# Attention in f16 with V as the loaded operand and a second pass of scores, and the expert weights split during attention

## The chip, the cores and the metric

The kernel runs on one core of a Trainium2 chip. The time is device time in microseconds (us) of one execution. The engines are PE (TensorE), DVE (VectorE), ACT (ScalarE), POOL (GpSimd) and SP (SyncE, which here only issues transfers). Each runs its own list of instructions in order; they meet only through semaphores.

## The reference

A layer of cross attention, and behind it a layer of eight experts of which each token uses two.

```python
# x: (4, 1024, 256); ctx: (4, 154, 256); 16 heads of 16
h = layernorm(x)
q, k, v = h @ Wq.T + bq, ctx @ Wk.T + bk, ctx @ Wv.T + bv      # split into heads
attn = softmax(q k^T / sqrt(16))
x = x + (attn v) @ Wo.T + bo
n = layernorm(x)
probs = softmax(n @ router_w + router_b)                       # 8 experts
comb = the two largest probs, 0 elsewhere
x = x + sum_e comb[:, e] * (gelu(n @ up[e].T) @ down[e].T)     # 256 -> 1024 -> 256
```

## The kernel before

There are 4096 tokens in 32 tiles of 128, eight tiles to a batch. The kernel has four stages.

**Start.** Keys and values of all four batches are projected. The keys stand in f32 in `KB`, one masked copy for each head, so that one product of 128 rows gives several heads side by side. The values are split into three bf16 parts and sorted into 20 chunks of 128 (head, key) rows by products with a matrix of picks (`pick_values`); each batch's values are placed in `Vcur` by transfers (`put_values`).

**Attention**, in steps (`tick`) that every engine walks through in the same order. Step n makes the scores of tile n, turns and weighs tile n-1, and finishes tile n-2 (output projection, residual, second norm). Two steps are a pair. For a tile, PE computes six groups of scores in f32 (`scores`, 128 queries x 462 or 308 columns), DVE takes each head's extreme (`take_max`), ACT the exponentials, head by head with that extreme as bias (`expo`, into `SX`, queries on partitions). PE turns the 20 chunks of `SX` by f32 transposes (`turn_probs`), ACT and DVE split what comes out into two f16 parts (`take_hi`, `take_lo`), and PE weighs the values with these parts as the loaded operand and V as the moving one: 20 chunks x 5 products of 34 columns (`weigh`). `normalise` divides by the sums. In `bank_uses` the order of the shared PSUM banks TR and PJ is counted out; all waits refer to it. Once a batch is through, DVE finds each token's experts (`route`, 24 dependent steps) and POOL writes the (token, weight) rows into a list in DRAM by indirect transfers (`scatter`, 16 to a batch, a gate instruction ahead of each 4).

**Between.** The expert weights must be split into two f16 parts each (64 pieces of 512 columns, eight to an expert). In attention POOL does 32 of them alone (`take_piece`, three instructions each). The other 32 are done behind attention in eight halves of an expert (`load_half`, `first_part` on ACT, `second_part` on DVE), while POOL scatters the last batch's lists and DVE makes the table of blocks.

**Experts.** 71 blocks of 128 tokens are gathered, put through their expert and added to the output. This stage's code is the same in both kernels.

## Time and profile before

| | us |
|---|---|
| median of 3 runs | 952.18 (949.88 to 955.45) |
| profiled execution | 955.27, of which the span of its instructions is 953.4 |
| start of the span to the first scores | 41.1 |
| first scores to the last tile's normalise | 439.4 |
| from there to the first expert product | 65.9 |
| expert stage | 407.0 |
| busy: PE, DVE, ACT, POOL | 87%, 57%, 56%, 49% |

The span is what the instructions cover; 1.87 us of the execution lie around it. PE is the busiest engine in both long stages, and the slices of the profile show a trough of some 60 us between them. In that trough the chain of waits runs over POOL's indirect transfers.

### The profile page before, as it was taken

Reading aid. Unit: us, or ns where it says so; the run is one execution under the profiler, and the core shown is the slowest. Engines: PE = TensorE matmul, PEld = TensorE weight load, DVE = VectorE, ACT = ScalarE, POOL = GpSimd, SP = SyncE. Lnnn points to the kernel's source line nnn. Section 1 sums busy time; section 2 is a strip of 40 time slices with the busy share of each in tenths; the row PEclk is TensorE's granted clock in tenths of the full one; section 3 lists DMA queues with packets and bytes.
Section 4 is the critical chain, followed back from the end, with each engine's and each line's share of the span. In section 5 each row is a group of like instructions: output and inputs, shape, how many; then the busy total and the mean of one; then the engine's idle time right before and its main releaser. Section 6 shows DMA issues by size and latency. Waiting matters only on the chain.

```text
span 953.4 us, 25994 instructions
## 1 busy us (share of the span) xinstructions
PE 825.2 (87%) x7630; PEld 591.7 (62%) x7631; DVE 546.3 (57%) x1295; ACT 533.7 (56%) x1243; POOL 470.3 (49%) x601
## 2 busy tenths in 40 slices
PE   6799999988988889988930199999999999999995
PEld 4577777666766667766710056666676666666663
DVE  5677777767758677787657144444444444444441
ACT  4587777666766667756633154554554454554551
POOL 1013343455523665427648535565565566655542
PEclk9899999989999999999965599999999999999998
DMA  4012222122221333211246179988889898899994
GB/s 148 23 51 63 67 75 75 46 64 48 76 67 46 63 58 92 58 46 49 58 163 220 29 113 145 143 140 137 131 153 143 143 142 144 139 142 141 154 130 54
DMA packets 205489, 94.81 MB, mean 99 GB/s; under 512 B 169024, under 2 KB 197568, under 8 KB 204384
## 3 DMA queue, kind: packets, MB, share of 16 engines
q1 hardware_dynamic: 189648, 75.71, 39.0%
q0 software_dynamic: 15760, 18.05, 13.0%
q8 instruction: 48, 0.79, 0.4%
q14 instruction: 33, 0.27, 0.1%
HBM read 37.28 MB, written 18.03 MB: 58 GB/s over the span
## 4 chain that ended last, share of the span: by engine, by line
PE 36%; DMA 8%; POOL 4%; issue 3%; DVE 2%; ACT 1%; SPq 0%; POOLq 0%; DVEq 0%; ACTq 0%
PE banks L881 16%; PE banks L895 15%; DMA out_dram<-lo,ids 5%; POOL list_dram L539 3%; DMA out_dram<-hi,ids 2%; PE banks L869 1%; PE banks L699 1%; POOL gate L515 1%; PE banks L729 1%; PE banks L745 1%; DVE n L1167 1%; PE banks L712 1%; DMA list_dram<-ent,pos 0%; DMA lst<-list_dram 0%; ACT hi L960 0%
## 5 line engine op out<-in xcount | busy, mean ns | idle before, releaser
L881 PE MATMUL banks<-W,lo 128*128 x852 | 197.7, 382 | 5.4 <-issue 3.8
L950 ACT ACTIVATE SX<-banks,mx 128x154 f32<-128x154 f32 x512 | 163.8, 392 | 68.7 <-DVE mx L1128 68.4
L895 PE MATMUL banks<-W,SX 128*128 x1704 | 197.8, 273 | 1.4 <-DVE lo L1406 1.3
L1399 DVE SCALAR_TENSOR_TENSOR vp<-SX,vp 128x512 f16<-128x512 f32 x142 | 98.5, 693 | 165.9 <-ACT vp L1081 163.9
L895 PEld LDWEIGHTS banks<-W,SX 128*128 128x128 f16 x1704 | 166.3, 98 | 36.7 <-issue 3.0
L699 PE MATMUL banks<-W 128*128 (+2 forms) x384 | 173.7, 543 | 5.0 <-issue 3.2
L515 POOL TENSOR_TENSOR gate<-gate 128x1 f32<-128x1 f32 x158 | 81.8, 518 | 145.7 <-DMA out_dram<-lo,ids 43.5
L881 PEld LDWEIGHTS banks<-W,lo 128*128 128x128 f16 x852 | 83.8, 98 | 93.7 <-issue 11.4
L1137 DVE TENSOR_TENSOR lo<-banks,hi 128x512 f16<-128x512 f32 x160 | 109.8, 687 | 41.8 <-ACT hi L960 40.9
L1128 DVE TENSOR_REDUCE mx<-banks 128x3 f32<-128x462 f32 (+1 forms) x192 | 110.6, 576 | 40.0 <-PE banks L699 37.6
L960 ACT ACTIVATE hi<-banks 128x512 f16<-128x512 f32 x160 | 96.0, 601 | 53.0 <-PE banks L712 50.2
L1077 ACT ACTIVATE SX<-banks 128x512 f32<-128x512 f32 x142 | 84.8, 597 | 72.0 <-PE banks L881 69.2
L712 PEld LDWEIGHTS banks<-cst,SX 128*128 128x128 f32 x640 | 80.8, 143 | 55.7 <-issue 44.3
L729 PE MATMUL banks<-vp,hi 128*128 128x34 bf16 (+1 forms) x1920 | 97.3, 178 | 20.2 <-DVE attn L1146 20.2
L729 PEld LDWEIGHTS banks<-vp,hi 128*128 128x128 f16 x1920 | 94.4, 96 | 26.7 <-issue 24.3
L614 POOL DMA_INDIRECT out_dram<-lo,ids x54 | 86.6, 1604 | 32.9 <-issue 30.6
L1069 ACT ACTIVATE lo<-banks 128x256 f16<-128x256 f32 x71 | 27.2, 384 | 130.4 <-PE banks L869 128.8
L712 PE MATMUL banks<-cst,SX 128*128 128x128 f32 x640 | 97.5, 276 | 2.0 <-DVE lo L1137 2.0
L1081 ACT ACTIVATE vp<-SX 128x512 f16<-128x512 f32 x142 | 89.4, 629 | 6.2
L729 PE MATMUL banks<-vp,lo 128*128 128x34 bf16 (+1 forms) x1280 | 92.7, 177 | 0.0
L539 POOL DMA_INDIRECT list_dram<-ent,pos x64 | 71.8, 1122 | 17.1 <-issue 16.7
L604 POOL DMA_INDIRECT hi<-n_dram,idg x71 | 73.5, 1035 | 11.2 <-issue 9.9
(133 smaller groups left out, 1011.6 us busy)
## 6 DMA issues: line engine op xcount, KB each, us to landing
W<-experts_dram SPq DMA_DIRECT2D x32, 256.0 KB
SX<-experts_dram SPq DMA_DIRECT2D x6, 1024.0 KB, 6.5
xt<-x_dram SPq DMA_DIRECT2D x16, 256.0 KB
xr<-x_dram SPq DMA_DIRECT2D x32, 128.0 KB, 2.8
out_dram<-x SPq DMA_DIRECT2D x32, 128.0 KB
n_dram<-n SPq DMA_DIRECT2D x32, 128.0 KB
SX<-vp SPq DMA_TRANSPOSE x142
vp<-experts_dram SPq DMA_DIRECT2D x2, 1024.0 KB, 8.6
```

Of the source, the lines that this page charges most:

```text
L515: nc.gpsimd.tensor_tensor(gate[:, 1:2], gate[:, 0:1], gate[:, 0:1], ALU.add).then_inc(gate_step, 1)
L539: pool.indirect_dma_start(out=list_dram, out_offset=bass.IndirectOffsetOnAxis(ap=pos[:, k, t:t + 1], axis=0), in_=ent[:, t, k, :], in_offs ...
L699: mm(SC[g % SLOTS][:, 0:w * SK], qT[:, c, par, :], KB[:, bass.ds((p // BATCH_PAIRS) * COLS + (c * HALF + h * SK), w * SK)], start=True, st ...
L712: last = nc.tensor.transpose(PT[(par + j) % 2][:, c * P:(c + 1) * P], SX[:, par, (4 * j + c) * P:(4 * j + c + 1) * P], ident)
L729: last = mm(O[:, h0 * VH:h0 * VH + w], probs[:, c * P:(c + 1) * P], Vcur[:, at:at + w], start=c == 0 and n == 0, stop=c == CHUNKS - 1 and ...
L881: last = mm(UP[par][u], xgT[:, par, xa, c, :], W16[:, bass.ds(v + (at + wa * PIECE), PIECE)], start=c == 0 and n == 0, stop=c == DC - 1 an ...
L895: last = mm(Y[:, 0:D], hT[slot][:, k // 4, ha, k % 4], W16[:, bass.ds(v + (at + wa * PIECE), D)], start=k == 0 and n == 0, stop=k == F // ...
L950: last = A(SX[:, par, head * SK:(head + 1) * SK], SC[g % SLOTS][:, h * SK:(h + 1) * SK], ACT.Exp, bias=mx[:, head:head + 1], scale=-1.0)
L960: A(hi[:, j * 4 * P:(j + 1) * 4 * P], PT[(par + j) % 2], ACT.Copy).then_inc(hi_done, 1)
L1128: V.tensor_reduce(mx[:, h:h + w], SC[g % SLOTS][:, 0:w * SK].rearrange("p (h k) -> p h k", k=SK), AX.X, ALU.min).then_inc(s_max, 1)
L1137: V.tensor_tensor(lo[:, at], PT[(par + j) % 2], hi[:, at], ALU.subtract).then_inc(pt_empty, 1)
L1399: V.scalar_tensor_tensor(hN[slot][:, u, 1], hh[:, par, u * 512:(u + 1) * 512], H_SCALE, hN[slot][:, u, 0], ALU.mult, ALU.subtract).then_in ...
```

## The change

Nearly all of the code ahead of the expert stage is written anew.

- **Queries and keys** are split into two f16 parts (`take_q`, `take_q_rest`, `take_keys`, `keys_rest`) and packed for two heads at a time (a duo) into 96 rows: first part against first, second query part against first key part, first against second. The packing is done by transfers: keys once at the start, 24 of them on the queues of SP and ACT (`place_keys`), queries for each pair of tiles, 12 of them on SP's queue (`pack`).
- **Scores** are eight f16 products of 308 columns (one to a duo), of which only the largest value of each head is taken. Rows 96 to 127 of the packed queries then receive these maxima, split into two f16 parts, turned by one product (`split_max`, `turn_max`) and placed by one ACT instruction of 32 partitions x 1024 columns (`place_max`); the keys' rows 96 to 127 hold constants that subtract them.
- **Shifted scores** are computed a second time, now with keys on the output partitions (`shifted_scores`: 16 products of 128 keys x 128 queries and 8 of 64 keys), so the exponentials come out already turned: five ACT instructions of 128x512 a tile.
- **Weighing** (`weigh`) loads V (f32, 34 columns) and moves the exponentials in f32, 128 columns: 24 products a tile, written by turns to partitions 0 to 33 and 64 to 97 of the bank O. The result is head by query and has to be copied (`take_weighed`) and turned back (`turn_weighed`, four f32 transposes) before `normalise`.
- The f32 transposes of `SX`, the split of the probabilities, the picks of values and the values' transfers are gone. Both norms are applied by ACT instead of DVE; POOL makes one or two more small instructions for each. The logits come out as tokens x experts, without a turn.
- **Expert pieces**: 60 of 64 are split in attention, two a step, first part on ACT, second part by turns on POOL and DVE; four are left for the step that finishes the last tile. Keys and values of a batch lie in the place of the pieces that overwrite them once that batch is weighed.
- **Scatter** has a gate ahead of each two transfers; in attention it is spread over the steps, one unit of two a step. All loops over tiles are written out.

On PE, a stretch of one step of attention before (a step has more such rows, in the same pattern; W is the memory of keys and experts, vp the current values):

```order
L699 MATMUL banks<-W 128x308
L699 MATMUL banks<-W 128x462
L712 MATMUL banks<-cst,SX 128x128 x4
L729 MATMUL banks<-vp,hi 128x34 x3
L729 MATMUL banks<-vp,lo 128x34 x2
```

The second half of an odd step now (area holds the packed queries, W the packed keys and V, cst the identity):

```order
L647 MATMUL banks<-W,area 128x308
L671 MATMUL banks<-area,W 128x128 x4
L647 MATMUL banks<-W,area 128x308
L712 MATMUL banks<-wo_sb,atT 128x256 x2
L647 MATMUL banks<-W,area 128x308
L683 MATMUL banks<-SX,W 34x128 x4
L671 MATMUL banks<-area,W 64x128 x8
L683 MATMUL banks<-SX,W 34x128 x4
L656 MATMUL banks<-ident,mh 64x128
L683 MATMUL banks<-SX,W 34x128 x8
```

Scores (L647), shifted scores (L671) and weighing (L683) now alternate within a step, and the turn of the maxima (L656) stands ahead of the last run of weighing.

On SP, whose list is only transfers, a pair's share in attention before:

```order
L394 DMA out_dram<-x 128x256
L395 DMA n_dram<-n 128x256
L416 DMA W<-experts_dram 128x512
L386 DMA xr<-x_dram 128x256
```

and now, at an odd step:

```order
L371 DMA xr<-x_dram 128x256
L392 DMA area<-area 32x2x256 x8
L395 DMA area<-area 32x2x256 x4
L379 DMA out_dram<-x 128x256
L380 DMA n_dram<-n 128x256
L351 DMA xt<-x_dram 128x2x256
L400 DMA lo<-experts_dram 128x512 x2
```

The twelve transfers of the next pair's queries stand between the load of a residual and the stores of a finished tile.

The diff, cut to what the prediction speaks of:

```diff
+            def pack(p):
+                if not pair_there(p):
+                    return
+                to = QP[p % 2].rearrange("p (c a) k -> p c a k", c=DC)
+                sp.wait_ge(q_hi, p + 1)
+                if p > 1:
+                    sp.wait_ge(st_full, TURNS * 2 * (p - 1))
+                for a in range(4):
+                    for r in (0, 2):
+                        sp.dma_start(to[r * 32:(r + 1) * 32, :, a, :], qh[a * 32:(a + 1) * 32]).then_inc(packed[p % 2], 16)
+                sp.wait_ge(pj_empty, PJ_USE[p, "q"] + 1)
+                for a in range(4):
+                    sp.dma_start(to[32:64, :, a, :], ql[a * 32:(a + 1) * 32]).then_inc(packed[p % 2], 16)
...
+            def scatter(b, t):
+                if t == 0:
+                    pool.wait_ge(scattered, 16)
+                    pool.wait_ge(rt_step, ROUTE_STEPS * (b + 1) + 1)
+                gate_op(b * UNITS + t)
+                for k in range(2):
+                    pool.indirect_dma_start(
+                        out=list_dram, out_offset=bass.IndirectOffsetOnAxis(ap=pos[:, k, t:t + 1], axis=0),
+                        in_=ent[:, t, k, :], in_offset=None).then_inc(scattered, 16)
+            def second_piece(i):
+                pool.wait_ge(piece_hi, i + 1)
                 first, second = piece_parts(i)
+                G.tensor_scalar(early_piece[i % SLOTS], early_piece[i % SLOTS], W_SCALE, None, ALU.mult).then_inc(piece_up, 1)
+                pool.wait_ge(piece_up, i // 2 + 1)
+                G.tensor_tensor(second, early_piece[i % SLOTS], first, ALU.subtract).then_inc(piece_lo[0], 1)
...
+            def scores(n, j):
                 if not tile_there(n):
                     return
-                c, h, w = GROUPS[g]
-                if n is not 0 or g >= SLOTS:
-                    pe.wait_ge(exp_done, 6 * n + g - 2)
-                mm(SC[g % SLOTS][:, 0:w * SK], qT[:, c, par, :],
-                   KB[:, bass.ds((p // BATCH_PAIRS) * COLS + (c * HALF + h * SK), w * SK)],
+                p, par = divmod(n, 2)
+                if j == 0 and par == 0:
+                    pe.wait_ge(packed[p % 2], 16 * 12 * (p // 2 + 1))
+                if DUOS * n + j > 1:
+                    pe.wait_ge(s_max, DUOS * n + j - 1)
+                mm(SC[j % 2][:, 0:DUO], QP[p % 2][0:PACK, j, par * P:(par + 1) * P], keys_of(n // BATCH_TILES, j)[0:PACK],
                    start=True, stop=True).then_inc(s_full, 1)
...
+            def turn_max(n):
+                if not tile_there(n):
+                    return
+                pe.wait_ge(m_parts, 2 * n + 2)
+                if n > 0:
+                    pe.wait_ge(m_rows, n)
+                mm(MT[0:SIDE, 0:P], mh[:], ident16[:], start=True, stop=True).then_inc(m_full, 1)
+            def shifted_scores(k, g):
+                p, par = divmod(k, 2)
+                turn = TURNS * k + g
+                if g == 0:
+                    pe.wait_ge(m_rows, k + 1)
+                if turn > 1:
+                    pe.wait_ge(exp_done, turn - 1)
                 for c in range(4):
+                    for quad, s, _, key, n, row in chunk(4 * g + c):
+                        last = mm(ST[turn % 2][row:row + n, c * P:(c + 1) * P], keys_of(k // BATCH_TILES, 2 * quad + s)[:, key:key + n],
+                                  QP[p % 2][:, 2 * quad + s, par * P:(par + 1) * P], start=True, stop=True)
+                last.then_inc(st_full, 1)
...
+            def weigh(k, g):
+                pe.wait_ge(exp_done, TURNS * k + g + 1)
+                if g == 0 and k > 0:
                     pe.wait_ge(attn_done, k)
-                for c in range(4 * j, 4 * j + 4):
-                    h0 = P * c // SK
-                    w = VH if h0 == H - 1 else 2 * VH
-                    for n, (probs, part) in enumerate(((hi, 0), (hi, 1), (hi, 2), (lo, 0), (lo, 1))):
-                        at = c * VCOLS + part * 2 * VH
-                        last = mm(O[:, h0 * VH:h0 * VH + w], probs[:, c * P:(c + 1) * P],
-                                  Vcur[:, at:at + w], start=c == 0 and n == 0,
-                                  stop=c == CHUNKS - 1 and n == 4, skip_group_check=True)
+                for i in range(4 * g, 4 * g + 4):
+                    for quad, s, kind, _, _, _ in chunk(i):
+                        last = mm(O[s * SIDE:s * SIDE + 2 * VH, quad * P:(quad + 1) * P],
+                                  values_of(k // BATCH_TILES, quad)[:, s, kind].rearrange("p s v -> p (s v)"), SX[:, k % 2, i * P:(i + 1) * P],
+                                  start=quad == 0 and kind == 0, stop=quad == QUADS - 1 and kind == KINDS - 1, skip_group_check=True)
                 last.then_inc(pv_done, 1)
...
+            def turn_weighed(m):
+                if not tile_there(m):
+                    return
+                pe.wait_ge(o_taken, m + 1)
+                for quad in range(QUADS):
+                    last = nc.tensor.transpose(O[:, quad * P:(quad + 1) * P], OS[:, quad * P:(quad + 1) * P], ident)
+                last.then_inc(o_turned, 1)
...
+            def tick(n):
+                p, par = divmod(n, 2)
                 k, m = n - 1, n - 2
+                more = par == 0 and pair_there(p + 1)
+                late = par == 0 and pair_there(p - 2)
+                coming = par == 1 and pair_there(p + 2)
+                scores(n, 0)
+                scores(n, 1)
+                shifted_scores(k, 0)
+                shifted_scores(k, 1)
+                turn_weighed(m)
+                if more:
+                    project_q(p + 1, 0)
+                scores(n, 2)
+                shifted_scores(k, 2)
+                if more:
+                    project_q(p + 1, 1)
+                scores(n, 3)
+                weigh(k, 0)
+                weigh(k, 1)
+                scores(n, 4)
+                turn_attn(m)
+                if par == 0 and (p, "count") in PJ_USE:
+                    count_experts((p - 2) // BATCH_PAIRS - 1)
+                scores(n, 5)
+                shifted_scores(k, 3)
+                scores(n, 6)
+                project_out(m)
+                scores(n, 7)
+                weigh(k, 2)
+                shifted_scores(k, 4)
+                if late:
+                    turn_n2(p - 2)
+                weigh(k, 3)
+                turn_max(n)
+                weigh(k, 4)
+                if late:
+                    logits(p - 2)
+                if coming:
+                    turn_x(p + 2)
...
+            def expo(k, g):
+                if not tile_there(k):
+                    return
+                turn = TURNS * k + g
+                act.wait_ge(st_full, turn + 1)
+                if k > 1:
+                    act.wait_ge(pv_done, TURNS * (k - 2) + g + 1)
+                A(SX[:, k % 2, g * 4 * P:(g + 1) * 4 * P], ST[turn % 2], ACT.Exp, scale=HD ** -0.5).then_inc(exp_done, 1)
+            def take_weighed(m):
+                if not tile_there(m):
+                    return
+                act.wait_ge(pv_done, TURNS * (m + 1))
+                if m > 0:
+                    act.wait_ge(o_turned, m)
+                A(OS[:], O, ACT.Copy).then_inc(o_taken, 1)
+            def place_max(n):
+                p, par = divmod(n, 2)
+                act.wait_ge(m_full, n + 1)
+                A(QP[p % 2][PACK:P, :, par * P:(par + 1) * P], MT[0:2 * H, 0:P].unsqueeze(1).broadcast_to([2 * H, DUOS, P]),
+                  ACT.Copy).then_inc(m_rows, 1)
...
+            def first_piece(i):
+                if i >= OWN * PIECES:
+                    act.wait_ge(pv_done, TURNS * BATCH_TILES * ((i - OWN * PIECES) // LATE + 1))
+                act.wait_ge(piece_in[i % SLOTS], 16 * (i // SLOTS + 1))
+                A(piece_parts(i)[0], early_piece[i % SLOTS], ACT.Copy, scale=W_SCALE).then_inc(piece_hi, 1)
...
+            def split_max(n):
+                if not tile_there(n):
+                    return
+                dve.wait_ge(s_max, DUOS * (n + 1))
+                if n > 0:
+                    dve.wait_ge(m_full, n)
+                V.tensor_scalar(mh[:, 0:H], mx[:], 1 / M_SCALE, None, ALU.mult).then_inc(m_parts, 1)
+                dve.wait_ge(m_parts, 2 * n + 1)
+                V.scalar_tensor_tensor(mh[:, H:2 * H], mx[:], 1 / M_SCALE, mh[:, 0:H], ALU.mult, ALU.subtract).then_inc(m_parts, 1)
```

## Rows read from the trace of the kernel before

**Rows 1.** The page: PE's busy tenths in 40 slices of 23.8 us.

```profile
PE   6799999988988889988930199999999999999995
```

**Rows 2.** Windows: length, busy us of each engine (instructions), granted clock, DMA share, GB/s.

```profile
100.00:150.00 50.00, 47.97 (x570) 36.01 (x569) 36.94 (x84) 35.47 (x102) 19.74 (x28) 1.00 0.22 66
200.00:250.00 50.00, 45.35 (x514) 33.85 (x512) 32.89 (x73) 32.36 (x93) 34.46 (x46) 0.97 0.25 52
...
600.00:700.00 100.00, 98.68 (x689) 67.72 (x688) 43.91 (x109) 50.80 (x91) 58.48 (x72) 1.00 0.91 141
```

**Rows 3.** PE's turn of attn: duration min/median/max, first and last start.

```profile
L738 PE MATMUL banks<-cst,attn x64: 272/306/456, 62.1 to 481.1; 128*128 128x128 f32 x64
```

**Rows 4.** The same, 55 to 150 us only.

```profile
L738 PE MATMUL banks<-cst,attn x14: 272/290/308, 62.1 to 138.5; 128*128 128x128 f32 x14
```

**Rows 5.** The chain of waits, two stretches: start, length, what.

```profile
453.09 0.48 PE banks L753 x4
453.57 0.78 PE banks L699 x2
454.35 0.86 PE banks L745 x4
455.21 0.44 PE banks L712 x4
455.65 0.49 PE banks L729 x20
456.15 0.61 PE banks L699 x2
456.76 0.96 PE banks L760 x4
...
557.49 2.62 PE banks L895 x24
560.33 2.59 PE banks L881 x12
```

**Rows 6.** Groups by line and form: busy us, mean ns, idle before, releaser.

```profile
L960 ACT ACTIVATE hi<-banks 128x512 f16<-128x512 f32 x160 | 96.0, 601 | 53.0 <-PE banks L712 50.2
...
L1391 DVE SCALAR_TENSOR_TENSOR lo<-banks,lo 128x256 f16<-128x256 f32 x71 | 30.1, 424 | 6.7 <-ACT lo L1069 3.3
L1128 DVE TENSOR_REDUCE mx<-banks 128x2 f32<-128x308 f32 x64 | 29.7, 464 | 0.3
L556 POOL TENSOR_TENSOR W<-W 128x512 f32 x24 | 27.7, 1155 | 4.4 <-POOL W L554 4.4
...
L965 ACT ACTIVATE atT<-banks 128x256 f32<-128x256 f32 x32 | 12.4, 387 | 2.9 <-PE banks L738 2.9
```

**Rows 7.** Timeline of the stretch between: start, us, what, idle before.

```profile
499.21 2.30 POOL L515 TENSOR_TENSOR gate<-gate 128x1 f32<-128x1 f32 x1 [10.36 <-DVE tok L1271]
...
501.67 2.89 POOL L539 DMA_INDIRECT list_dram<-ent,pos  x1 [0.16 <-POOL gate L515]
...
531.33 0.96 POOL L539 DMA_INDIRECT list_dram<-ent,pos  x1 [0.30 <-issue]
535.65 7.71 SPq L473 DMA_DIRECT2D lst<-list_dram  x8
...
546.39 4.88 PE L881 MATMUL banks<-W,lo 128*128 x12 [0.32 <-issue]
```

**Rows 8.** Timeline of the start.

```profile
0.93 0.17 DVE L1278 MEMSET ones<- 128x128 bf16 x1 [0.93 <-PEq L1483]
1.05 0.07 DVE L1279 MEMSET cnt<- 128x8 f32 x1
...
41.07 2.31 PE L699 MATMUL banks<-W 128*128 128x462 f32 x6 [0.86 <-ACT W L1046]
```

**Rows 9.** Transfers from SBUF to SBUF on SP's queue: issue ns, and landing.

```profile
L403 SPq DMA_DIRECT2D vp<-W x20: 464/486/750, 40.9 to 380.1; - x20
...
DMA to landing us min/median/max: 1.9/2.3/3.0
```

More of the change, by code:

```diff
@@ L595, in _ @@
+            for t in range(T8):
+                scatter(B - 1, t)
             pool.wait_ge(n2_stored, 16 * (TILES + 2))
             pool.wait_ge(x2_stored, 16 * (TILES + 2))
-            pool.wait_ge(pv_done, TURNS * TILES)
+            for last in (E * PIECES - LATE - 2, E * PIECES - 1):
+                pool.wait_ge(*second_parts_done(last))
             def gather(t, j, count):
@@ L825, in _ @@
+                if coming:
+                    turn_x(p + 2)
+            pe.wait_ge(wk_in, 16)
+            pe.wait_ge(ctx_in, 32)
+            for f in range(DC):
+                keys(f)
+            pe.wait_ge(cst_in_s, 16)
+            turn_x(0)
+            pe.wait_ge(wv_in, 48)
+            pe.wait_ge(init_done, 5)
+            for f in range(2):
+                mm(O[:, f * D:(f + 1) * D], one_row[:], bv_row[:], start=True, stop=True)
             values(0)
-            values(1)
-            pe.wait_ge(cst_in_s, 16)
@@ L1065, in take_xgT @@
+            for n in range(TICKS + 2):
+                tick(n)
             def take_xgT(t, par):
@@ L1121, in take_max, with take_q_rest @@
-            def take_max(n, g):
+            def take_q_rest(p):
+                dve.wait_ge(q_hi, p + 1)
+                if p > 0:
+                    dve.wait_ge(packed[(p - 1) % 2], 16 * 12 * ((p - 1) // 2 + 1))
+                for f in range(DC):
+                    last = V.scalar_tensor_tensor(ql[:, f, :], PJ[:, f * 2 * P:(f + 1) * 2 * P], bq_sb[:, f:f + 1], qh[:, f, :],
+                                                  ALU.add, ALU.subtract)
+                last.then_inc(pj_empty, 1)
@@ L1343, in _ @@
+            ln1_aggr(1)
+            dve.wait_ge(wv_in, 48)
+            dve.wait_ge(v_zero, 7)
+            for b in range(B):
+                take_values(b)
+            dve.wait_ge(wts_in, 64)
+            for n in range(TICKS + 2):
+                tick(n)
+            route(B - 1, 4, count=PJ_USE[PAIRS + 2, "count"])
             steps = 0
```

1078 lines of the change are left out of this document (451 added, 627 removed).

## The prediction

> **What bounds the kernel now.** The page's slices come first [rows 1]: PE is busy at eight or nine tenths in slices 2 to 18 (attention) and from slice 24 on (experts), with a trough between. The windows show how different the long stages are [rows 2]: from 600 to 700 us PE works 98.7 of 100, so that stage is PE's streaming and the change leaves it alone; in attention PE works 48.0 of 50 in a quiet stretch and 45.4 of 50 where lists are scattered, all at a granted clock of 0.97 to 1.00, and DVE and ACT follow with some 70%. The turn of `attn`, once a tile, is the metronome [rows 3, 4]: seven tiles from 62.1 to 138.5 are 12.73 us a tile, all 32 from 62.1 to 481.1 are 13.52. The difference, 31 x 0.79 = 24 us, is routing, 8 us for each of three batches.
>
> In the trough the end is set by POOL [rows 7]: gate at 499.21, last list transfer at 531.33, lists loaded from 535.65, first expert product at 546.39. Most single transfers took 0.96 + 0.30 of issue, as the last did, but one took 2.89 and the first gate 2.30, while DVE split the halves of experts.
>
> **PE's work for one tile.** Prices come from the chain [rows 5]. An f32 product streams at four cycles a column: four records of 256 columns (two products) are 0.86. An f16 product streams at one: 24 of 256 columns are 2.62, 12 of 512 are 2.59, so 128 columns cost 0.056 and 308 cost 0.131.
>
> Before: scores 4 x 0.78 + 2 x 0.61 = 4.3; five groups of transposes at 0.44 = 2.2; weighing 5 x 0.49 = 2.5; output projection 0.86; turn of `attn` 0.2; half a pair's query projection 0.86, two turns 0.48 and logits 0.48. Sum 11.9 of the 12.73.
>
> After: scores 8 x 0.131 = 1.05; shifted scores 24 x 0.056 = 1.34; turn of the maxima 0.06; four turns of `OS` 0.44; turn of `attn`, both projections and the turns as before, 2.4; logits about 0.1. Without weighing 5.4. Weighing is 24 f32 products of 128 columns, 0.215 each: 5.2 if they run one behind the other. No row shows two products at once. [...] I take 2.6 to 3.5: below about 3.5 the exact value decides little, because other engines then set the step (next part). So PE's sum is 8 to 9, against 10.6 one behind the other.
>
> [...]
>
> **The pace of a pair.** Handovers are 0.2 each (0.16 stood between gate and transfer [rows 7]). ACT's 128x512 is 0.60, 256 columns 0.39, so 0.84 ns a column; DVE's maximum of 308 columns 0.46, its 256-column ops 0.42 [rows 6]. `place_max`, 1024 columns, is 0.60 + 512 x 0.84 ns = 1.03. Busy sums for a step: ACT 5 exponentials 3.0, `OS` 0.6, `place_max` 1.03, two pieces 1.2, `atT` and norms 1.2, half of query split and two turns 1.0: 8.0. DVE 8 x 0.46 + normalise 0.7 + residual with its sums 1.2 + piece 0.7 + (even only) sums 1.3 and `take_q_rest` 0.85: 8.4 even, 6.6 odd, with waits nearer 9.5 and 7.5. POOL a piece in two instructions of about 1.1 [rows 6], residual, six small ones and in routed steps two transfers: 5 to 8. SP: 23 issues a pair at 0.35 to 0.49.
>
> Even step, from its first scores: ACT copies `xnT` and `OS`, PE turns `OS` at 1.6 to 2.05, normalise ends at 3.05; DVE then does sums, two maxima, the query rest (which waits for PE's projection) and the fifth maximum, to 6.7; PE's seventh score waits for it, about 1.4 us; then projection 0.86, weighing and shifted scores 0.9, turn 0.24, weighing 1.4, logits: 11.3. Odd step: the first weighing waits for normalise until 2.65, the last for the fifth exponential, about 0.5; end at 9.2. Mean 10.25, with 0.15 for drains not covered: 10.4 a tile. Routing adds to DVE 24 dependent steps of a quarter us; I take 6 us a batch (3 to 10), under the 8 of now, since the scatter is spread.
>
> **The sum**, against the profiled 955.27 (span 953.4 and 1.87 around it):
> - Start to the first turn of `attn`: 62.1 before, with first scores at 41.1 [rows 8]. The picks of values (80 products and their copies, 10 us) go. New are clearing 9856 f16 columns on DVE (0.1 us for 120 columns [rows 8]: 8.2 us, to 9.3), 24 key transfers on two queues at 0.49 (12 each, 6 us, landing 2.3 [rows 9]), 12 query transfers, and four POOL copies of 2464 columns, with no row: 2.1 us each at DVE's memset rate, 5.6 at POOL's 1155 ns for 512 [rows 6]. Chain: keys out at 13, split at 16, placed at 22, queries packed at 31; POOL free at 23 to 37. First scores at 33 (30 to 44). The first step is paced by maxima (5 us), the next by PE: first turn at 51.5.
> - 31 tiles x 10.4 = 322, routing 18, the last steps without scores -2: to 390.
> - To the gate: 18.1 before, 17 now (no turn of logits; the four last pieces hide behind the chain): 407.
> - Scatter: 535.65 - 499.21 = 36.4 before. Now 15 x 1.26 + 8 gates at 0.36 = 21.8 to the last transfer instead of 32.1, then the same 4.3: 26.1, to 433.
> - List loads to first product 10.7 and experts 407.0, unchanged: 851. With 1.87: 852.7, and 850 against the median (952.18/955.27).
>
> Splitting 28 more pieces in attention costs ACT 0.6 and DVE or POOL 0.7 to 2.2 a piece beside PE; as a saving in the trough it is worth only the 10 us of POOL's slow transfers, since POOL's chain sets the trough's end.
>
> **Rivals.**
> 1. One behind the other: weighing 5.2, PE's sum 10.6, waits of some 1.2 a step: 11.9 a tile, routing 12. 51.5 + 369 + 12 - 2 + 461 = 891, 893 with the frame, 890 by the median. For it: every row of the trace shows PE's products one after another [rows 5]. [...] Chance 0.30.
> 2. Queries packed late, which is the way to slower than before. The 12 transfers start when DVE's sums of an even step are through (9.7) and must land before the next even step: 12 x 0.49 + 2.3 = 8.2, or 12 x 0.75 + 3.0 = 12 by the longest [rows 9], against 10.8 until then. At the median it is hidden; at the longest a pair grows by 1.2 (870 in all). Slower than before needs a mean pace of 13.52 + 21.7/31 = 14.2, a pair of 28.4, that is 1.4 us for each transfer. At that the time is 955 and up. Chance 0.04.
> 3. Step n's scores and step n-1's weighing overlap better than in my hand chain: pace 9.3, limited by ACT's 8.0 and handovers, 816. Chance 0.07.
> 4. The step is not faster at all (maxima and shifted scores wait on each other across steps, pace 13.5, and the start takes back the trough's gain): 945 to 955. Chance 0.03.
>
> **Chances and range.** The forecast with its bounds (pace 9.8 to 11.2, start 30 to 44, routing 9 to 30) is 828 to 882 and has 0.56. With rival 1 it spans 828 to 905, 8 in 10 or more. A measurement of this kernel tells about 0.5% from no change. Faster by more 0.94, within 0.02, slower by more 0.04.
>
> **What would show it.** The period of the turn of `attn` near 10.4 in quiet stretches. PE's weighing: eight products (16 records) in some 0.9 us if two run at once, 1.7 if not. PE's idle before scores ended by DVE's maxima, and before weighing by `attn`. List transfers in the trough all near 0.96. SP's packed queries landing ahead of the even step. A period of 11.9 with 5 us of weighing is rival 1; PE waiting for SP's transfers at even steps is rival 2; first scores later than 41 mean that POOL's copies or the clearing were mis-sized.

## The result and the profile after

The changed kernel takes 851.69 us (median of 4 runs, 846.88 to 858.82), the kernel before 953.82 on the same chip (949.88 to 956.85): a ratio of 0.894, with a 95% interval of 0.886 to 0.902. The forecast was 850, in a range of 828 to 905. The profiled execution took 858.82, with a span of 857.0; it is the slowest of the four. The first column below was forecast against the profiled execution of before, so it is to be compared with this one. The ratios of this document leave out an execution that took over 1.5% longer than the fastest of its kernel: one of a2's, and the profiled one of c2.

| event, us from the start of the span | forecast | measured |
|---|---|---|
| first scores | 33 | 34.1 |
| first turn of `attn` | 51.5 | 58.5 |
| last turn of `attn` | 390 | 389.3 |
| gate of the last batch's scatter | 407 | 411.2 |
| lists loaded from | 433 | 437.2 |
| first expert product | 444 | 448.5 |
| end of the span | 851 | 857.0 |

The page's slices of the changed kernel (PE's busy tenths and granted clock, slices of 21.4 us), against [rows 1]:

```profile
PE   6798999799888898893019999899999999999994
PEclk9689999989999999996559999999999999999998
```

Attention ends in slice 18 of shorter slices. Beside the trough PE's clock is low in slice 1, lower than before (28.5 to 35.3 us in the kernel before, 24.9 to 38.5 and 41.9 to 48.7 now), and it dips in between.

Windows of the changed kernel (length, busy us of PE, PEld, DVE, ACT, POOL, granted clock, DMA share, GB/s), against [rows 2]:

```profile
100.00:150.00 50.00, 45.86 (x514) 36.15 (x515) 35.36 (x104) 35.91 (x68) 27.55 (x42) 1.00 0.41 124
...
170.00:178.00 8.00, 7.97 (x54) 6.42 (x51) 2.40 (x7) 2.94 (x6) 4.55 (x7) 0.50 0.21 52
600.00:700.00 100.00, 99.81 (x693) 68.07 (x691) 44.38 (x112) 51.39 (x92) 58.20 (x74) 1.00 0.91 145
```

In a quiet stretch PE is busy 45.9 of 50 where it was 48.0, ACT is as busy as before, DVE by 1.6 us less, POOL by 8 us more. The expert stage is the same. The second row is a stretch of attention in which PE never rests and yet gets half its clock; it is explained below.

PE's turn of `attn`, whole attention and then six quiet periods (duration, first and last start), against [rows 3, 4]:

```profile
L703 PE MATMUL banks<-cst,attn x64: 270/274/421, 58.5 to 389.3; 128*128 128x128 f32 x64
...
L703 PE MATMUL banks<-cst,attn x14: 270/272/275, 78.4 to 139.5; 128*128 128x128 f32 x14
```

Quiet: (139.5 - 78.4 - 0.1) / 6 = 10.17 us a tile (two records a tile, the second 0.1 behind the first) where it was 12.73. All: 330.8 / 31 = 10.67. So 31 x 0.5 = 16 us beyond the quiet pace are routing and its consequences, where it was 24.

An odd step of PE in that stretch (start, length, what), against [rows 5]:

```profile
107.30 1.07 PE L683 MATMUL banks<-SX,W 128*34 128x128 f32 x16 [0.42 <-DVE attn L1100]
108.30 0.30 PE L647 MATMUL banks<-W,area 96*128 96x308 f16 x1
...
109.32 1.11 PE L712 MATMUL banks<-wo_sb,atT 128*128 128x256 f32 x4
110.27 0.30 PE L647 MATMUL banks<-W,area 96*128 96x308 f16 x1
110.49 0.63 PE L683 MATMUL banks<-SX,W 128*34 128x128 f32 x8
110.96 0.39 PE L671 MATMUL banks<-area,W 128*64 128x128 f16 x8
```

Weighing shows two records to a product: eight products are 1.07, four 0.63. The difference, 0.44 for four, is 0.11 each, half of the 0.215 that 128 f32 columns cost one behind the other. Rows start before the one ahead has ended (the last 0.2 of a row lies beside the next), so what a row costs is the distance to the next start. Summed like that over six quiet tiles (waits left out), PE spends a tile: weighing 2.94, shifted scores 1.45, scores 1.33, query projection 0.89, output projection 0.92, turns of `OS` 0.47, logits 0.46, other turns 0.89. The sum is 9.35, and 0.82 of waits makes the period of 10.17.

The trough, against [rows 7]:

```profile
411.20 0.37 POOL L480 TENSOR_TENSOR gate<-gate 128x1 f32<-128x1 f32 x1 [5.20 <-issue]
411.86 0.99 POOL L512 DMA_INDIRECT list_dram<-ent,pos  x1 [0.29 <-issue]
413.15 0.96 POOL L512 DMA_INDIRECT list_dram<-ent,pos  x1 [0.30 <-issue]
...
431.63 0.96 POOL L512 DMA_INDIRECT list_dram<-ent,pos  x1 [0.30 <-issue]
```

All sixteen transfers are 0.96 to 0.99; gate to list load is 26.0 us where it was 36.4 and was forecast as 26.1.

### The profile page after: what moved, and what is told of

The parts are those of the page before. It is cut to its first block, busy times and chain, and to the rows that moved or that the text cites. A ratio compares the mean times of both kernels' runs of the same rounds, so it can differ in the third digit from the quotient of the medians.

```text
span 857.0 us, 20938 instructions
## 1 busy us (share of the span) xinstructions
PE 731.3 (85%) x6130; PEld 525.4 (61%) x6131; DVE 449.1 (52%) x1267; ACT 447.4 (52%) x811; POOL 480.6 (56%) x655
## 4 chain that ended last, share of the span: by engine, by line
PE 35%; DMA 10%; issue 3%; POOL 3%; SPq 0%; POOLq 0%; ACT 0%; DVE 0%; ACTq 0%; DVEq 0%
PE banks L840 17%; PE banks L854 16%; DMA out_dram<-lo,ids 6%; DMA out_dram<-hi,ids 2%; POOL list_dram L512 2%; PE banks L828 2%; DMA hi<-n_dram,idg 1%; DMA list_dram<-ent,pos 1%; POOL gate L480 1%; DMA lst<-list_dram 0%; SPq L430 0%; POOLq L112 0%; SPq L425 0%; DVE lo L1328 0%; ACT lo L1018 0%
## 5 line engine op out<-in xcount | busy, mean ns | idle before, releaser
L1336 DVE SCALAR_TENSOR_TENSOR area<-SX,area 128x512 f16<-128x512 f32 x142 | 98.6, 694 | 164.7 <-ACT area L1030 162.6
L1078 DVE TENSOR_REDUCE mx<-banks 128x2 f32<-128x308 f32 x256 | 115.1, 472 | 68.2 <-PE banks L647 66.4
L1026 ACT ACTIVATE SX<-banks 128x512 f32<-128x512 f32 x142 | 84.8, 597 | 70.6 <-PE banks L840 69.0
L683 PE MATMUL banks<-SX,W 128*34 128x128 f32 x1536 | 109.6, 281 | 10.1 <-DVE attn L1100 6.3
L925 ACT ACTIVATE SX<-banks 128x512 f32<-128x512 f32 x160 | 91.8, 596 | 44.2 <-PE banks L671 42.7
L683 PEld LDWEIGHTS banks<-SX,W 128*34 128x34 f32 x1536 | 79.4, 113 | 35.0 <-ACT SX L925 17.3
L1030 ACT ACTIVATE area<-SX 128x512 f16<-128x512 f32 x142 | 89.5, 630 | 6.2
L647 PE MATMUL banks<-W,area 96*128 96x308 f16 x256 | 73.3, 309 | 19.7 <-DVE mx L1078 12.8
L828 PE MATMUL banks<-cst,hi 128*128 128x128 f32 x142 | 27.8, 278 | 41.5 <-DMA hi<-n_dram,idg 39.6
L671 PE MATMUL banks<-area,W 128*128 128x128 f16 (+1 forms) x768 | 59.2, 224 | 0.5 <-ACT area L940 0.5
L519 POOL TENSOR_SCALAR lo<-lo 128x512 f32<-128x512 f32 x15 | 22.5, 1500 | 58.1 <-ACT W L965 58.0
L671 PEld LDWEIGHTS banks<-area,W 128*128 128x128 f16 (+1 forms) x768 | 47.9, 104 | 10.8 <-ACT SX L925 3.1
L1343 DVE TENSOR_SCALAR lo<-banks,lst 128x256 f32<-128x256 f32 x54 | 26.1, 484 | 41.8 <-PE banks L854 32.4
```

The source lines that it names most:

```text
L671: last = mm(ST[turn % 2][row:row + n, c * P:(c + 1) * P], keys_of(k // BATCH_TILES, 2 * quad + s)[:, key:key + n], QP[p % 2][:, 2 * quad + ...
L683: last = mm(O[s * SIDE:s * SIDE + 2 * VH, quad * P:(quad + 1) * P], values_of(k // BATCH_TILES, quad)[:, s, kind].rearrange("p s v -> p (s ...
L925: A(SX[:, k % 2, g * 4 * P:(g + 1) * 4 * P], ST[turn % 2], ACT.Exp, scale=HD ** -0.5).then_inc(exp_done, 1)
L1026: A(hh[:, par, of], UP[par][u], ACT.Gelu, scale=1 / (X_SCALE * W_SCALE)).then_inc(gelu_done, 1)
L1030: A(hN[slot][:, u, 0], hh[:, par, of], ACT.Copy, scale=H_SCALE).then_inc(h_hi, 1)
L1078: V.tensor_reduce(mx[:, 2 * j:2 * j + 2], SC[j % 2][:, 0:DUO].rearrange("p (h k) -> p h k", k=SK), AX.X, ALU.max).then_inc(s_max, 1)
```

## Experiments

Kernels of one group ran on the same chip with the kernel before; a1 is the changed kernel again. Medians of a group can be told apart to about 0.5%, so where less is at stake the reading goes by the trace. A lone line of "..." in a diff marks what is left out.

**a1, the changed kernel again.** 

> The changed kernel as it is, beside its variants on the same chip: 847 to 859 as in its first four runs, with stretches of a granted clock of 0.5 behind PE's waits in the routed steps.

847.0 (845.6 to 850.5), ratio 0.888 (0.885 to 0.891). Attention was through at 383.9 instead of 388.7.

**a2, weighing ordered by side.**

```diff
-                for i in range(4 * g, 4 * g + 4):
-                    for quad, s, kind, _, _, _ in chunk(i):
+                for side in range(2):
+                    for quad, s, kind, i in [(*c[:3], i) for i in range(4 * g, 4 * g + 4) for c in chunk(i) if c[1] == side]:
```

Eight products written by turns took 1.07 in the changed kernel, where eight of 0.215 one behind the other would be 1.72. My reading was that a product runs beside its neighbour if the two write different partitions. Ordered by side, they would do so only where the side changes: I estimated 1.4 to 1.7 us for eight products, weighing at 3.6 to 5.2 a tile and, with PE's waits of 0.9 a tile as a cushion, a time of 868 to 910.

> The weighing products of a run ordered by side (all that write partitions 0 to 33, then all that write 64 to 97), nothing else changed. [...] Rival (a product of f32 with 34 loaded columns is simply cheaper than four cycles a column): the order is worth nothing, 851 and 1.07.

855.1, ratio 0.894 (0.890 to 0.898). The step's last run, in the trace of a2:

```profile
100.94 1.50 PE L683 MATMUL banks<-SX,W 128*34 128x128 f32 x16
```

and PE's turn of `attn`, six quiet periods of a2:

```profile
L703 PE MATMUL banks<-cst,attn x14: 270/272/275, 64.2 to 128.1; 128*128 128x128 f32 x14
```

The last run (four products on one side, then four on the other) went from 1.07 to 1.50. The other runs stayed as they were, though they too are ordered by side, two products on one, then two on the other:

```profile
99.04 0.64 PE L683 MATMUL banks<-SX,W 128*34 128x128 f32 x8
105.58 1.07 PE L683 MATMUL banks<-SX,W 128*34 128x128 f32 x16 [0.42 <-DVE attn L1100]
```

With the 0.2 that every row has beyond its slots of 0.215, eight products by turns take four slots (1.07), and the last run takes six (1.50), not the seven that it would take if one product alone overlapped at the change of side. The starts of its sixteen records say the same: four alone, four pairs, four alone, 0.109 apart. So two products of each side run side by side there. In the runs of two and two everything runs in pairs, as by turns: if only direct neighbours could, four products would take three slots and not two. Both are what comes out if a product starts beside the one two places ahead of it on the other side, but not beside the one three places ahead. (The records do not say which side they write; that is read from the order in the code.)

The time lies under the 868 to 910 that I expected. A tile's weighing went from 2.94 to 3.39, not to 3.6 and more, because I had not worked out the runs of four. The period grew by the same 0.46 (10.63): what PE gains or loses comes through whole.

**c1, each run on one side.**

```diff
-            quad, c = divmod(i, 4)
-            return [(quad, c % 2, c // 2, (KEY_FIRST, KEY_SECOND)[c // 2], P, 0)]
+            half, at = divmod(i, 8)
+            side, at = divmod(at, 4)
+            quad, kind = 2 * half + at // 2, at % 2
+            return [(quad, side, kind, (KEY_FIRST, KEY_SECOND)[kind], P, 0)]
```

together with a2's order. 

> The chunks of a tile are numbered so that each run of weighing products writes one side only (partitions 0 to 33 or 64 to 97), and the last run goes side by side; products, sizes and results as before. Theory (products overlap only with a neighbour on the other side; the last run alone went from 1.07 to 1.50 us when ordered by side, and the period of a tile grew by the same 0.47): weighing goes from 2.9 us a tile to 5.2, and since PE's stream sets the pace nearly all of it comes through: 12.2 to 12.6 a tile, 910 to 925. Rival 1 of the prediction had the same weighing with waits that shrink: 11.9 a tile, 890.

871.2 (868.9 to 871.9), ratio 0.913 (0.909 to 0.918), in another group. In the trace of c1, a run of eight, and one of four that stands beside shifted scores of 64 rows:

```profile
110.72 1.50 PE L685 MATMUL banks<-SX,W 128*34 128x128 f32 x16 [0.42 <-DVE attn L1102]
...
115.03 0.27 PE L685 MATMUL banks<-SX,W 128*34 128x128 f32 x1
115.04 0.24 PE L673 MATMUL banks<-area,W 128*64 128x128 f16 x1
115.14 0.27 PE L685 MATMUL banks<-SX,W 128*34 128x128 f32 x1
```

Its turn of `attn`, six quiet periods:

```profile
L705 PE MATMUL banks<-cst,attn x14: 270/272/276, 67.5 to 134.8; 128*128 128x128 f32 x14
```

The period is 11.20, 1.03 above. I had expected 2.0 to 2.4, but weighing grew by only 1.2 a tile (2.94 to 4.13) and all of PE's work by 1.4, while its waits shrank from 0.82 to 0.45: runs still overlap where they meet, and the records of weighing at 115 us alternate with those of 64-row shifted scores (128*64) and still start 0.11 apart. No run has products strictly one behind the other, so that end (5.2 a tile) stays an estimate; 0.11 against 0.215 a product within a run is shown. From the first turn of `attn` to the last c1 takes 353.9 and a1 328.1, 0.83 a tile: PE waits for packed queries nowhere in c1 and 6.9 us in a1, so a slower step takes back part of what it costs.

**a3, half of DVE's maxima.**

```diff
-                V.tensor_reduce(mx[:, 2 * j:2 * j + 2], SC[j % 2][:, 0:DUO].rearrange("p (h k) -> p h k", k=SK), AX.X, ALU.max).then_inc(s_max, 1)
+                V.tensor_reduce(mx[:, 2 * j:2 * j + 2], SC[j % 2][:, 0:DUO].rearrange("p (h k) -> p h k", k=SK)[:, :, 0:SK // 2], AX.X, ALU.max).then_inc(s_max, 1)
```

> DVE takes each head's largest score over the first 77 of its 154 keys only (the shift is then not the maximum, the exponentials are still divided by their own sum). PE and ACT do what they did. Theory A (PE's own stream, 45.5 of 50 us busy, sets the pace): at most the waits of PE for maxima go, 0.3 us a tile: 840 to 851. Theory B (the prediction's: the chains over DVE set the step): DVE's 8 x 0.47 become 8 x 0.28, 1.5 us a tile less, pace 9.0 or less, 800 to 815.

844.0 (840.2 to 851.8), ratio 0.885 (0.880 to 0.891). Turn of `attn` in a3:

```profile
L703 PE MATMUL banks<-cst,attn x14: 270/272/274, 78.0 to 138.6; 128*128 128x128 f32 x14
```

1.2 us of DVE's work a tile went (eight times 0.47 to 0.32), and the period fell by 0.09, to 10.08. DVE's maxima don't set the pace. Theory A.

**a4, queries packed by 24 transfers.**

```diff
                     for r in (0, 2):
-                        sp.dma_start(to[r * 32:(r + 1) * 32, :, a, :], qh[a * 32:(a + 1) * 32]).then_inc(packed[p % 2], 16)
+                        for c in range(DC):
+                            sp.dma_start(to[r * 32:(r + 1) * 32, c, a, :], qh[a * 32:(a + 1) * 32, c]).then_inc(packed[p % 2], 16)
```

and the same for `ql`. 

> The queries of a pair are packed by 24 transfers of half the size instead of 12, the same bytes on the same queue of SP. Theory (SP's issues stand at the edge: PE waited for packed queries in 5 of 16 pairs, up to 2.6 us): 12 more issues of 0.45 a pair come through nearly whole, a pair grows by 4 to 5.5, 915 to 940, and the granted clock falls in more places. Rival (the transfers are hidden): 851 to 857.

983.0 (977.7 to 985.1), ratio 1.029 (1.025 to 1.033): slower than the kernel before, and far above the 915 to 940 of the theory. PE's waits in attention, first in a1 and then in a4 (total, times, longest):

```profile
PE banks L647 <- DMA area<-area: 6.9, 5, 2.7
```

```profile
PE banks L649 <- DMA area<-area: 108.7, 15, 10.7
```

SP's queue in the changed kernel, and then in a4:

```profile
103.77 5.68 SPq L392 DMA_DIRECT2D area<-area  x8
109.50 2.53 SPq L395 DMA_DIRECT2D area<-area  x4
```

```profile
103.19 10.79 SPq L393 DMA_DIRECT2D area<-area  x16
114.02 5.02 SPq L397 DMA_DIRECT2D area<-area  x8
```

The same bytes take 15.8 us of issues instead of 8.2 (one issue is 0.60 at the median in the changed kernel and 0.59 in a4), so the count of transfers is what is paid. PE waits 3 to 11 us at nearly every even step. Its clock falls around each of these waits: the stretches at half clock between 50 us and 400 us add up to 104 us in a4, whose attention goes on to 517 us, and to 10 in the whole of a1's attention. 12 more transfers a pair cost 136 us over 16 pairs, 8.5 a pair, of which the waits are 108.7 / 15 = 7.2 and the clock is part of the rest.

**b1, part of the packing on ACT's queue.** The four transfers of `ql` are issued by ACT behind `expo(k, 1)` of an odd step.

```diff
                 expo(k, 1)
+                if par == 1:
+                    pack_rest(p + 1)
```

> The four transfers of the second query parts are issued by ACT (behind its second exponential of an odd step, and at the start), SP keeps eight of the twelve. Theory (SP's queue is at its edge, PE waited 6.9 us for packed queries in five places, and the granted clock fell behind the longest): these waits go, 5 to 10 us: 837 to 842. Rival (ACT is the tighter engine): ACT pays four issues of 0.5 in each odd step, its exponentials come later, and nothing or up to 1 us a pair is lost: 847 to 863.

854.2 (848.8 to 857.9), ratio 0.894 (0.888 to 0.900); b2 beside it 853.1. In b1 PE's waits for packed queries are 1.7, and there is a new one:

```profile
PE banks L709 <- ACT atT L956: 9.8, 15, 1.0
```

ACT issues and computes in one order, and three of its four issues stand in one row of 2.16 us ahead of the third exponential:

```profile
107.75 2.16 ACTq L923 DMA_DIRECT2D area<-area  x3
110.01 0.60 ACT L932 ACTIVATE SX<-banks 128x512 f32<-128x512 f32 x1 [2.08 <-PE banks L680]
```

The quiet period grew from 10.17 to 10.64. A wait was exchanged for another one, and the theory of 837 to 842 fell.

**b2, ACT's last four pieces at the end of its step.**

```diff
-                for i in pieces[:1] if n != TILES + 1 else pieces:
+                for i in pieces[:1] if n != TILES + 1 else ():
                     first_piece(i)
...
+                for i in pieces if n == TILES + 1 else ():
+                    first_piece(i)
```

> ACT makes the first parts of the last four pieces at the end of its step instead of ahead of the last take of atT. Theory (those four conversions stood in the chain of the last tile: PE waited 2.3 for atT, and its projection then ran at half clock, 2.07 instead of 1.06): 2.5 to 3.5 us less from the last normalise to the gate, 844. Rival (the prediction's: they are hidden): nothing, 847.

853.1 (849.7 to 855.5), no different from b1 and b3: a gain of this size is not seen in the median. The place shows it. ACT in the changed kernel, and then in b2:

```profile
390.27 1.29 ACT L965 ACTIVATE W<-lo 128x512 f16<-128x512 f32 x2
391.47 0.37 ACT L949 ACTIVATE atT<-banks 128x256 f32<-128x256 f32 x1
```

```profile
389.76 0.38 ACT L949 ACTIVATE atT<-banks 128x256 f32<-128x256 f32 x1 [2.19 <-PE banks L703]
390.20 2.08 PE L712 MATMUL banks<-wo_sb,atT 128*128 128x256 f32 x4 [0.47 <-ACT atT L949]
```

The turn of `attn` stands at 389.2 in one and at 389.3 in the other; `atT` follows 2.3 behind it in the first and 0.5 in the second. From the last normalise to the gate b2 takes 20.7 where the changed kernel takes 22.5. The projection runs at half clock in both (2.07 and 2.08), so that part of the expectation failed.

**b3, routing spread over more steps.** For the first two batches DVE's two picks move to the next odd step, the counting to the even step after that, and the scatters move along.

```diff
+COUNT_AT = (7, 11, 14, 18)
...
-                if b is not None:
-                    route(b, 2)
+                if rest is not None:
+                    route(rest, 2)
```

with `rest` set at steps 13, 21, 27 and 35 instead of 11, 19, 27 and 35. 

> For the first two batches the routing steps of DVE are spread: maxima and sums of the logits in one odd step, the two picks in the next odd step, the counting in the even step after that, and the scatters moved along. Theory (a routed batch costs 5 to 9 us since up to 15 dependent DVE steps fall into one attention step, PE waits, and its granted clock falls for 6 to 10 us after it): these two batches cost 1 to 3 us each, 836 to 842. Rival (each DVE step comes through wherever it stands): 847 to 850.

853.0 (851.4 to 859.4). PE's waits for packed queries grew to 11.0, and the two batches still cost 6 us each beyond quiet steps. So the theory has fallen as it was stated, 836 to 842. Since the waits for queries grew by 4 us at the same time, a saving of that size in DVE's steps isn't excluded. What each batch still pays for was not taken apart.

**b4, DVE busy beside the scatter.**

```diff
+            for i in range(16):
+                if i:
+                    dve.wait_ge(again, i)
+                piece_again(E * PIECES - 2 + i % 2)
```

> While POOL scatters the last batch's lists DVE repeats 16 times the split of a piece (128x512, 0.67 us each, same values written again), as it did in the kernel before. Theory (POOL's transfers and gates of the kernel before were slowed by DVE's instructions): the transfers beside them take 2 to 2.9 us instead of 0.96 to 0.99, and the scatter grows from 20.4 by 6 to 12: 853 to 860. Rival (the slow ones came from something else in that stretch, the weights' transfers above all, 139 to 149 GB/s against 1 now): all transfers stay at 0.96 to 0.99, 847.

858.7 (one run). In the trace of b4, beside DVE's repeats (409.65 to 421.24) and then behind them:

```profile
412.00 1.38 POOL L513 DMA_INDIRECT list_dram<-ent,pos  x1 [0.15 <-issue]
413.69 1.12 POOL L513 DMA_INDIRECT list_dram<-ent,pos  x1 [0.30 <-issue]
414.84 0.64 POOL L481 TENSOR_TENSOR gate<-gate 128x1 f32<-128x1 f32 x1
...
423.75 0.96 POOL L513 DMA_INDIRECT list_dram<-ent,pos  x1 [0.30 <-issue]
```

Every POOL instruction is slower beside DVE's and none behind them. Two transfers with their gate grow from 2.64 to 3.63; over the repeats that is 3.4 us, little over half of the least I had expected. The single time of 858.7 can't tell this from nothing; the rows do. The kernel before had the same operation in instructions of 2048 columns, 2.28 us each, and its transfers took 2.89 [rows 7] and at most 2.98. So the longer the DVE instruction, the more POOL can lose: here up to 0.47 beside 0.67, there up to 2.0 beside 2.28. But not every POOL instruction loses time so: in the kernel before, a transfer at 524.99 took 0.96 while a DVE instruction ran from 524.97 for 2.33.

**c2, start and end mended.** b2's move; `take_values(0)` ahead of `take_q_rest(0)` on DVE; the first pair's four `ql` transfers on ACT's queue.

```diff
-            take_q_rest(0)
...
+            take_values(0)
+            dve.wait_ge(wq_in, 32)
+            take_q_rest(0)
+            take_values(1)
```

> Three small moves: ACT's last four pieces behind the last tile's chain, DVE's values of the first batch ahead of its query parts at the start (PE waited 3.1 us for them and its clock then fell for 10 us), and the first pair's last four packing transfers on ACT's queue. Theory: 1.9 at the end (seen), 3 to 6 at the start: 840 to 843. Rival (the start is bound by SP's transfers of keys and queries whatever PE does): 845 to 852.

842.2 (836.1 to 850.2), ratio 0.883 (0.879 to 0.887), within the theory's 840 to 843; the interval still touches that of a1 (0.885 to 0.891). First scores at 31.1, first normalise at 52.4 (a1: 33.7 and 53.3).

**c3, PE kept busy ahead of its waits.** c2 and in `tick`, among other places:

```diff
+                if n in (11, 19, 27):
+                    warm(9)
                 turn_max(n)
```

where `warm` issues f16 products of 128x384 into free columns of bank 2. 

> The same with f16 products of no use (128x384, into free columns of a bank) put ahead of PE's waits: at the start, in the two routed steps of three batches, and in the last tile's chain. Theory (the granted clock falls to half behind PE's waits, so a busy PE keeps it): no stretch of clock 0.5 in attention, the last projection in 1.1 instead of 2.1 and the last logits in 1.1 instead of 1.9; 3 to 10 us less than without them. Rival (the products come in the way, or the clock falls anyway): the same time or up to 5 more.

841.9 (837.0 to 845.4), ratio 0.884 (0.880 to 0.887). Windows of c2 and of c3 (second figure PE's busy us; the granted clock is third from the end):

```profile
20.00:50.00 30.00, 23.53 (x170) 15.64 (x169) 17.21 (x56) 10.28 (x18) 7.03 (x12) 0.72 0.57 114
140.00:180.00 40.00, 33.48 (x363) 25.92 (x357) 30.36 (x99) 25.59 (x48) 21.99 (x35) 0.96 0.39 119
```

```profile
20.00:50.00 30.00, 24.21 (x199) 16.73 (x198) 18.17 (x58) 12.35 (x22) 6.58 (x12) 0.89 0.63 123
140.00:180.00 40.00, 35.38 (x375) 26.27 (x373) 32.03 (x105) 26.40 (x52) 21.15 (x30) 1.00 0.36 105
372.00:390.00 18.00, 16.15 (x107) 10.04 (x104) 8.67 (x32) 4.40 (x9) 10.52 (x14) 1.00 0.20 63
```

In c3's trace the clock stays at full from 45 us to the end of the last tile's chain; the last projection takes 1.13. The last normalise stands at 373.2 (c2: 382.5), the list load at 417.3 (c2: 426.3). But the medians of the two are the same. c2's profiled execution was the longest of its six (850.2) and c3's the shortest (837.0), so the traces overstate the difference; and 4 of the 13 us between these two executions lie behind the list load, in the expert stage, whose code is the same. The mean clock of c3's runs (0.964 to 0.968, c2's 0.946 to 0.955) says that the clock is held in all of them. What takes the gain back in the other runs isn't in a trace and stays open.

**d1, c3 with part of the packing on POOL's queue.**

```diff
                     rstd2(n - 3)
+                if par == 1:
+                    pack_rest(p + 1)
```

> The filled kernel, and the four transfers of each later pair's second query parts issued by POOL at the start of an odd step; SP keeps eight. Theory (SP's queue still makes PE wait at a few pairs, 3.4 us in the last trace, and POOL has the slack that ACT had not: its odd step lost 1.0 to four issues): PE waits for packed queries nowhere, quiet steps stay at 9.41 and 10.92, 3 to 4 us less than 842. Rival (POOL's own issues are slower and delay its pieces and norms, which ACT then waits for): quiet odd steps grow by 0.3 to 1.0, 845 to 858.

838.3 (836.7 to 844.8), ratio 0.880 (0.876 to 0.885). PE waits for packed queries nowhere from 60 to 385 us, and the quiet period is unchanged:

```profile
L718 PE MATMUL banks<-cst,attn x14: 270/272/276, 71.7 to 132.8; 128*128 128x128 f32 x14
```

d1 is the fastest that was run, 12% under the kernel before. Against the changed kernel it is some 1%, by ratios of different groups (0.880, and 0.888 for a1) whose intervals meet at 0.885.

## Why the prediction was right

**Per-tile work of PE.** Forecast 8 to 9 without waits, measured 9.35. Shifted scores (1.34, measured 1.45) and projections were nearly right. Weighing was put at 2.6 to 3.5 and is 2.94. The 2.6 (two at a time, half of 5.2) is shown by no run of the kernel before; the changed kernel's rows show it, 0.11 a product, and some 0.1 more for each of four runs. Mis-sized were the scores, 1.05 for 1.33, and the logits: "about 0.1" counted the 8 columns that stream. Their records start 0.11 apart all the same, with a loaded operand that is now 128x128 in f32. They take 0.46 a tile, no less than in the old form (0.96 for a pair in [rows 5]).

**What sets the step.** Here the reasoning failed, and that the pace came out (10.4 forecast, 10.17 measured) is luck. The step named is "below about 3.5 the exact value decides little, because other engines then set the step": a2, c1 and a3 say the opposite. 0.45 more on PE gives 0.46, 1.4 more gives 1.03, and 1.2 less on DVE gives 0.09. PE's own stream is nine tenths of the step. The 0.15 that the forecast pace has for drains is shown by no run either; in its place the rows show those 0.1 for each run of weighing, which are in the 2.94. My hand chain had added DVE's maxima and ACT's placing in a row with PE's work, and the microsecond that was missing in PE's sum was made up for by waits that aren't there. From its first scores an even step was to take 11.3 and takes 11.6; an odd one was to take 9.2 and takes 8.7.

**Routing.** Forecast 18 in all (6 a batch). All 31 periods exceed the quiet pace by 15.5, and the last four, partly without scores and projections, are 7 shorter than quiet ones: so 22.5, or 7.5 a batch, with 5.7 us of waits for packed queries in it. Right in size, but a part of it is a term that I had not named. In the second routed step of the first batch PE waits 1.66 for DVE's maxima, and this follows:

```profile
166.44 0.30 PE L647 MATMUL banks<-W,area 96*128 96x308 f16 x1 [1.66 <-DVE mx L1078]
...
168.79 2.01 PE L683 MATMUL banks<-SX,W 128*34 128x128 f32 x16
170.73 1.88 PE L728 MATMUL banks<-wr_sb,n2T 128*128 128x8 f32 x8
```

From 168.3 to 178.3 everything on PE takes double (2.01 for 1.07). That is the window at clock 0.50 above. It goes with 4 us: the period is 15.9, where the same one in a1 is 11.9. So the stretch belongs to this execution and not to every one: in a1 the clock stayed full there after the same wait, and fell for 3.4 us each in three other places. In c3 and d1, where PE is filled up, it falls nowhere in attention after 45 us.

**Start.** First scores 33, measured 34.1. But the first turn of `attn` came 7 us late: I took 18.5 for the first two steps at full clock, and they took 24.4. PE waits 3.1 at 22.2 us for DVE, which had queued the values' copies behind query parts, and works at half clock from 25 to 38 and again from 42 to 49. In c2 that wait is gone, but PE waits 2.1 and 1.1 just ahead of its first scores and works at half clock from 30 to 47; the first normalise stands at 52.4 instead of 55.4. Filled up as well (c3), PE has one stretch at half clock, from 37 to 44, and the first normalise stands at 49.3.

**To the gate.** From the last turn of `attn`, forecast 17, measured 21.9. "The four last pieces hide behind the chain" was wrong: on ACT they stood in it (b2: 1.8). On DVE they run beside POOL's small instructions of the second norm, the longest of which is slower than in the kernel before (first row before, second now):

```profile
485.02 0.55 POOL L531 TENSOR_TENSOR rs<-rs,half_pow 128x1 f32<-128x1 f32 x1
396.26 0.91 POOL L497 TENSOR_TENSOR rs<-rs,half_pow 128x1 f32<-128x1 f32 x1
```

With the third instruction that is new, 2.7 us pass between DVE's mean and variance and ACT's norm, and 1.1 passed before DVE's norm; b4 makes DVE's splits the likely reason, but no run tests it here. The projection took 2.07 instead of 1.57 (0.5), and DVE waits 0.9 for the last list transfer of the batch before. The turn and the logits run at half clock (1.12 and 1.88), but they did so in the kernel before too (1.12 and 1.87), from which the 17 was made. What the half clock costs in this chain is read from c3, which has 1.13, 0.60 and 1.06: 2.3 in all.

**The scatter** was right by its own steps, and b4 bears out the reason given for it: DVE's splits slow POOL's transfers, as in [rows 7].

**The sum** is nearer than its terms. The start took 7.0 more than forecast, the 31 periods 7.7 less, the way to the gate 4.9 more, and all behind it 1.8 more.

**Rivals.** Serial weighing (0.30) was excluded by the trace. Its price of 890 stays open. The 2.3 a tile more of strictly serial products are an estimated 2.0 by c1's quiet period (1.03 for 1.2 of weighing), 847 + 32 x 2.0 = 911, but by c1's whole time (871.2 - 847.0 = 24 us for the same 1.2) only 46 us, 893. Packed queries late (0.04) is the one that I underrated. It happened in five of sixteen pairs, for 0.3 to 2.6 us each:

```profile
226.89 0.70 PE L647 MATMUL banks<-W,area 96*128 96x308 f16 x2 [2.60 <-DMA area<-area]
```

I had let the transfers start at 9.7 of an even step with 10.8 until the next. In the quiet pair above they start at 103.77, 10.4 into the step, behind a residual's load that waits for DVE's sums in the same queue, and the next even step starts at 113.75: 10.0 are left. The issue costs 0.60 each at the median and not the 0.49 of [rows 9], and the twelve take 8.2. With a landing of 2.3 [rows 9] nothing is left over. I put the point from which the kernel turns slower at 1.4 us a transfer; a4 doubled the count (24 of 0.66, in place of 12) and got there.

## What to carry to other kernels

Products that write only 34 of the 128 partitions gained from an order in which neighbours write different ones: 0.11 us a product by turns and 0.215 on one side, which is half their time. Here a product ran beside one on the other side up to two places ahead of it, and not three. Before a chain over several engines is believed, sum the engine with the most work again from the rows, products with few columns included (the logits stream 8 and took 0.46 us a tile): if it is at nine tenths, it is the first suspect for the bound, and one run with less work on another engine tells. Many small transfers on one queue were paid by count and not by byte (8.2 us of issues for twelve, 15.8 for twenty-four with the same bytes), and a queue that only just fits into a step is the next wait.

## What was not expected

- PE's wait can cost more than itself: at waits of 1.7 to 2.7 us the granted clock went to 0.5 for 3 to 10 us, in PE's own busiest stretches. Not at each one: the wait of 1.7 that ends at 155.1 in the changed kernel was followed by full clock.
- Shifted scores of 64 keys (f16) and weighing products (f32) overlap with each other as well: in c1 a record of the former (0.24 us) starts at 115.04, between two of the latter (0.27) at 115.03 and 115.14, which keep their distance of 0.11.
- Filling PE with products of no use moved the list load by 9 us in the trace (426.3 to 417.3) and yet the median of six runs by nothing.
